# Block queue in fill order, an expert loop that starts before the dispatch ends, accumulating gathers, and the last product in 128-column matmuls

### What is the reference?

```python
x = L0_attn_x                                   # (4, 1024, 128) float32
xn = layernorm(x)
# gated linear recurrence over time, per batch and channel
gate_x, gate_a = sigmoid(block_diag(xn, ig)), sigmoid(block_diag(xn, ag))
log_a = -8.0 * gate_a * softplus(a_param); a = exp(log_a)
normed = xn * gate_x * sqrt(clip(1 - exp(2 * log_a), 1e-7))
p = clip(shifted(cumprod(a, axis=1)), 1e-7)
h = p * cumsum(normed / p, axis=1)
# mixture of 8 experts, 2 for each of the 4096 tokens
topv, topi = top_k(xn @ gate_w + gate_b, 2); probs = softmax(topv)
for e in range(8):
    we = sum(probs * (topi == e))
    y = (silu(((xn @ w1[e] + b1[e]) * (xn @ w2[e] + b2[e])) @ wg[e] + bg[e])) @ w3[e] + b3[e]
    out = out + we[..., None] * y
return x + h + out
```

### Which lines change?

Blocks are queued as they fill: after 3, 5 and 8 chunks VectorE appends the blocks that became full (at the end, all that hold rows) to an order of blocks, and TensorE spreads that order over the partitions. The rows of a block are brought once GpSimd has signalled that their chunks have landed, so the loop no longer waits for the whole dispatch; the recurrence scans begin at step 7. The clips and gated inputs of batches 1 to 3 move from ahead of the loop into it. Results are stored block by block by SP with plain DMAs; GpSimd adds x, and each token's two expert rows, into the accumulator with accumulating DMAs, a chunk at a time when its last block is stored, and writes the chunk out. The last product is three 128-column matmuls into one accumulation. VectorE gets new work ahead of the loop: the order, the places of the rows on the way back and the last block of each chunk.

```diff
--- before.py
+++ after.py
-EXTRA = 5
+EXTRA = 3
 ROW = P + EXTRA
...
-FIRST = 4
+FIRST = 7
 LAST = FIRST + NC
+LOOPED = FIRST + NC - BODY
+UPDATES = (3, 5, CHUNKS)
+KNOWN = tuple(max(0, 4 * n - 7) for n in UPDATES[:-1]) + (NBLK,)
+NEWEST = (6, 4, 7)
+NEW = sum(NEWEST)
...
+        def relay(pool, landed, u):
+            for n in range(landed, UPDATES[u]):
+                pool.wait_ge(s_disp[n], 16 * TOPK * CT)
+            if u == len(UPDATES) - 1:
+                pool.wait_ge(s_pads, 16 * (E + 1))
+            pool.wait_ge(s_table, 4 * (u + 1) + (u == len(UPDATES) - 1))
+            pool.sem_inc(s_ready, KNOWN[u] - (KNOWN[u - 1] if u else 0))
+            return UPDATES[u]
...
+            def bring_rows(at, k):
                 i = at.slot(k, RING)
-                sp.dma_start(xg[:, i, :, :], slots_at(row)).then_inc(s_xg[i], 16)
-            def bring(at, e, e_next, row):
+                sp.wait_ge(s_ready, at.plus(k + 1))
+                sp.sem_inc(s_known, 1)
+                of_block = base_of(coming, base_row, at.plus(k), SLOTS)
+                if at.has(k - 4):
+                    sp.wait_ge(s_xl, at.plus(k - 3))
+                sp.dma_start(xg[:, i, :, :], rows_at(slots_dram, of_block)).then_inc(s_xg[i], 16)
+            def bring(at):
                 if at.has(2):
-                    if at.has(-2):
-                        sp.wait_ge(s_xl, at.plus(-1))
-                    bring_rows(at, 2, row)
+                    bring_rows(at, 2)
+                if at.has(0):
+                    e, e_next = pair(at.plus(0))
                 if at.has(1):
                     i = at.slot(1, 2)
                     if at.has(-1):
...
+                if at.has(-3):
+                    if at.static and at.plus(-3) == 0:
+                        sp.wait_ge(s_clear, 16)
+                    i = at.slot(-3, RING)
+                    to = base_of(going, base_y, at.plus(-3), (NBLK - 1) * BLK)
+                    sp.wait_ge(s_y, at.plus(-2))
+                    sp.dma_start(rows_at(ys_dram, to), y[:, i, :, :]).then_inc(s_yst[i], 16)
                 if at.has(0):
                     i = at.slot(0, 2)
                     if at.has(-2):
                         sp.wait_ge(s_S2, at.plus(-1))
                     sp.dma_start(wgs[:, i, :].bitcast(F32),
                                  wt[:, bass.ds(e * (WREC // BREC) + 2 * PART, 2 * PART)].bitcast(F32)).then_inc(s_wg[i], 16)
-            cols, tops = experts(0), bases(0)
+                if at.has(-4):
+                    i = at.slot(-4, RING)
+                    sp.wait_ge(s_yst[i], at.quarter(-4) * 16 + 16)
+                    sp.sem_inc(s_stored, 1)
...
             for j in range(2):
...
-            sp.wait_ge(s_attn, 2 * NC + 1)
-            sp.dma_start(decay[:, 0:TOK].rearrange("p (c h) -> p c h", h=P), xr).then_inc(s_xback, 16)
-            for i in range(RING):
-                sp.wait_ge(s_scat[i], 16 * HALVES * ((NBLK + RING - 1 - i) // RING))
-            yr = ys_dram.rearrange("(k c p) h -> p k c h", k=TOPK, p=P)
-            for g in range(YCHUNKS):
-                for k, buf in enumerate((gx, xnT)):
-                    sp.dma_start(buf[:, g * YT * P:(g + 1) * YT * P].rearrange("p (c h) -> p c h", h=P),
-                                 yr[:, k, g * YT:(g + 1) * YT, :]).then_inc(s_yin[g], 16)
-            orr = out.rearrange("b (c p) h -> p (b c) h", p=P)
-            for g in range(YCHUNKS):
-                sp.wait_ge(s_sum, g + 1)
-                sp.dma_start(orr[:, g * YT:(g + 1) * YT, :],
-                             mult[:, g * YT * P:(g + 1) * YT * P].rearrange("p (c h) -> p c h", h=P)).then_inc(s_out, 16)
-            sp.wait_ge(s_out, 16 * YCHUNKS)
+                bring_rows(At(0, j), 0)
+            steps(sp, bring, range(0, FIRST), range(LOOPED, NBLK + 4))
...
-            scaled = pool.alloc_register("scaled")
-            pool.reg_mov(scaled, FIRST - 2)
-            def step(at):
-                if at.has(-3):
-                    if at.static:
-                        pool.wait_ge(s_y, at.plus(-2))
-                    else:
-                        pool.wait_ge(s_y, scaled)
-                        pool.reg_add(scaled, scaled, 1)
-                    for h in range(HALVES):
-                        g.indirect_dma_start(out=ys_dram, in_=y[:, at.slot(-3, RING), h, :], in_offset=None,
-                                             out_offset=bass.IndirectOffsetOnAxis(ap=idx[:, at.slot(-3, BODY), h:h + 1], axis=0),
-                                             bounds_check=YROWS - 1, oob_is_err=False)\
-                            .then_inc(s_scat[at.slot(-3, RING)], 16)
-            steps(pool, step, range(0, FIRST), range(LAST, NBLK + 3))
+                    if c == n * CT and n in UPDATES:
+                        landed = relay(pool, landed, UPDATES.index(n))
+            landed = relay(pool, landed, len(UPDATES) - 1)
+            xr = x.rearrange("b (c p) h -> p (b c) h", p=P)
+            orr = out.rearrange("b (c p) h -> p (b c) h", p=P)
+            acc = mult[:].rearrange("p (c h) -> p c h", h=P)
...
+            done = [pool.value_load(until[0:1, n:n + 1], min_val=1, max_val=NBLK) for n in range(CHUNKS)]
+            def add_x(n):
+                pool.wait_ge(s_h, (n + 1) * CT + 1)
+                part = slice(n * CT, (n + 1) * CT)
+                g.dma_start(acc[:, part, :], xr[:, part, :], accum_op=ALU.add).then_inc(s_sumx[n], 16)
+            def add_rows(n, k, before, sem_of):
+                pool.wait_ge(before, 16 if k == 0 else 16 * CT)
+                for c in range(n * CT, (n + 1) * CT):
+                    g.indirect_dma_start(out=acc[:, c, :], out_offset=None, in_=ys_dram,
+                                         in_offset=bass.IndirectOffsetOnAxis(ap=posy[:, c, k:k + 1], axis=0),
+                                         compute_op=ALU.add).then_inc(sem_of, 16)
+            def give(n):
+                pool.wait_ge(s_sum1[n], 16 * CT)
+                part = slice(n * CT, (n + 1) * CT)
+                g.dma_start(orr[:, part, :], acc[:, part, :]).then_inc(s_out[n], 16)
+            for n in range(CHUNKS + 1):
+                if n < CHUNKS:
+                    add_x(n)
+                    pool.wait_ge(s_stored, done[n])
+                    pool.sem_inc(s_chunk, 1)
+                    add_rows(n, 0, s_sumx[n], s_sum0[n])
+                if n >= 1:
+                    give(n - 1)
+                if n < CHUNKS:
+                    add_rows(n, 1, s_sum0[n], s_sum1[n])
+            for n in range(CHUNKS):
+                pool.wait_ge(s_out[n], 16)
...
-            for g in range(CHUNKS + 3):
+            for g in range(CHUNKS + 2):
                 if g < CHUNKS:
                     part = slice(g * CT, (g + 1) * CT)
                     eng.wait_ge(s_var, g + 1)
                     a.activation(std[:, part], mv[:, part, 1], ACT.Sqrt, bias=eps[:]).then_inc(s_std, 1)
+                if 2 <= g < CHUNKS + 2:
+                    to_xnT(g - 2)
                 if 1 <= g <= CHUNKS:
                     normalise(g - 1)
                 if 2 <= g < CHUNKS + 2:
-                    to_xnT(g - 2)
-                if g >= 3:
-                    split(g - 3)
+                    split(g - 2)
...
-                        eng.wait_ge(s_scat[at.slot(-6, RING)], at.quarter(-6) * (16 * HALVES) + 16 * HALVES)
+                        eng.wait_ge(s_yst[at.slot(-6, RING)], at.quarter(-6) * 16 + 16)
                     for h in range(HALVES):
-                        last = a.activation(y[:, at.slot(-2, RING), h, :], p_y[:, h * BLK:h * BLK + P], ACT.Copy,
+                        last = a.activation(y[:, at.slot(-2, RING), h, :], p_y[:, h * P:(h + 1) * P], ACT.Copy,
                                             scale=wsel[:, at.slot(-2, RING), h:h + 1])
-                    last.then_inc(s_yhi, 1)
+                    last.then_inc(s_y, 1)
...
+            def blocks_of(n, u, full):
+                eng.wait_ge(s_ranked, n)
+                own.mark(v.tensor_scalar(reach[:], count[:, n, :], float(0 if full else BLK - 1), None, ALU.add))
+                own.sync()
...
+                own.sync()
+            def enqueue(u):
+                if u == len(UPDATES) - 1:
+                    eng.wait_ge(s_ranked, CHUNKS)
+                    v.tensor_copy(pad_row[:], count[0:1, CHUNKS, :]).then_inc(s_padrow, 1)
+                blocks_of(UPDATES[u], u + 1, u < len(UPDATES) - 1)
+                n, was = NEWEST[u], reached[:, u, :]
+                order_u = order[:, 0:n, :]
...
+                    own.sync()
+                v.tensor_tensor(diag[:], ident[:, 0:NBLK].unsqueeze(1).broadcast_to((P, 3, NBLK)),
+                                col[:].unsqueeze(2).broadcast_to((P, 3, NBLK)), ALU.mult).then_inc(s_found, 1)
...
+            def table(u):
+                now = slice(KNOWN[u - 1] if u else 0, KNOWN[u])
+                eng.wait_ge(s_spread, u + 1)
```

(170 more changed lines are left out.)

212 lines of the change are left out of this document (105 added, 107 removed).

### What did one profiled run look like?

The page is one execution under the profiler, slowest core; times in us unless marked ns, Lnnn a source line. Parts: engine busy times, 40 slices in busy tenths (PEclk is TensorE's granted clock), DMA queues, the critical chain, the costliest instruction groups (busy, mean ns, idle before and its releaser), DMA issues.

```text
span 341.4 us, 6532 instructions
## 1 busy us (share of the span) xinstructions
PE 228.1 (67%) x1629; PEld 203.5 (60%) x1631; DVE 244.9 (72%) x887; ACT 207.2 (61%) x513; POOL 167.9 (49%) x176
## 2 busy tenths in 40 slices
PE   0343333564910817999999999999999999984000
PEld 0233333532400217999998999899999999983000
DVE  0655777756759503688998998889898999874364
ACT  0433333437799603778887888788887888873000
POOL 8327787777978710044444344444443444445200
PEclk9999999996985675999999999999999999997555
DMA  5911244441830145779886988598859987874399
GB/s 141 304 54 51 80 131 141 151 123 50 166 105 32 43 157 192 263 240 349 276 304 212 354 293 297 204 356 304 292 208 328 315 293 273 293 224 118 103 334 300
DMA packets 59969, 72.15 MB, mean 211 GB/s; under 512 B 12026, under 2 KB 46877, under 8 KB 59952
## 3 DMA queue, kind: packets, MB, share of 16 engines
q1 hardware_dynamic: 54624, 63.35, 56.8%
q0 software_dynamic: 4544, 8.57, 7.7%
q10 hardware_dynamic: 784, 0.05, 0.1%
HBM read 19.00 MB, written 12.79 MB: 93 GB/s over the span
## 4 chain that ended last, share of the span: by engine, by line
PE 47%; POOL 23%; issue 9%; DVE 7%; DMA 6%; ACT 3%; SPq 3%; ACTq 1%; DVEq 0%; POOLq 0%
POOL slot_rows L451 23%; PE bank L957 12%; PE bank L958 10%; PE bank L959 10%; PE bank L1002 7%; SPq L376 3%; PE bank L980 2%; PE bank L1004 2%; DMA xnT<-expert_rows 2%; DMA apar<-L_attn_a_param 2%; PE bank L1005 1%; ACT rows L576 1%; DMA expert_rows<-rows,idx 1%; PE bank L1010 1%; DVE zl L828 1%
## 5 line engine op out<-in xcount | busy, mean ns | idle before, releaser
L466 POOL DMA_INDIRECT expert_rows<-rows,idx x78 | 78.3, 1003 | 118.7 <-DVE rows L836 106.8
L451 POOL DMA_INDIRECT slot_rows<-rows,posu x64 | 79.7, 1245 | 28.6 <-issue 18.9
L957 PE MATMUL bank<-xh,w 128*128 128x256 f32 x156 | 48.9, 313 | 4.2 <-DVE xl L824 3.3
L957 PE MATMUL bank<-zh,wgs 128*128 128x256 f32 x156 | 47.4, 304 | 1.6 <-DVE zl L828 1.6
L576 ACT ACTIVATE rows<-bank,bst 128x256 f32<-128x256 f32 x78 | 32.8, 471 | 25.3 <-PE bank L959 25.3
L959 PE MATMUL bank<-xl,w 128*128 128x256 f32 x156 | 45.0, 289 | 0.0
L958 PE MATMUL bank<-xh,w 128*128 128x256 f32 x156 | 45.0, 289 | 0.0
L1002 PE MATMUL bank<-w3t,sh 128*128 x156 | 42.0, 335 | 4.0 <-DVE sl L841 2.1
L959 PE MATMUL bank<-zl,wgs 128*128 128x256 f32 x156 | 44.2, 283 | 0.0
L958 PE MATMUL bank<-zh,wgs 128*128 128x256 f32 x156 | 44.1, 283 | 0.0
L828 DVE TENSOR_TENSOR zl<-rows,zh 128x512 fp32r<-128x512 f32 x39 | 27.0, 693 | 18.9 <-ACT zh L581 18.9
(11 more groups left out here) (154 smaller groups left out, 575.0 us busy)
## 6 DMA issues: line engine op xcount, KB each, us to landing
w<-wt SPq DMA_DIRECT2D x39, 512.0 KB, 3.1
wgs<-wt SPq DMA_DIRECT2D x39, 512.0 KB
rows<-slot_rows SPq DMA_DIRECT2D x39, 133.0 KB
mult<-L_ffn_w SPq DMA_DIRECT2D x24, 128.0 KB, 3.7
rows<-L_attn_x SPq DMA_DIRECT2D x8, 256.0 KB, 6.6
mult<-L_ffn_wg SPq DMA_DIRECT2D x8, 256.0 KB, 3.7
gx<-expert_rows SPq DMA_DIRECT2D x4, 512.0 KB, 6.3
xnT<-expert_rows SPq DMA_DIRECT2D x4, 512.0 KB, 6.2
```

The lines of the kernel that those rows point to most:

```text
L451: g.indirect_dma_start(out=slots_dram, in_=rows[:, c, :], in_offset=None, out_offset=bass.IndirectOffsetOnAxis(ap=posu[:, c, k:k + 1], axi ...
L466: g.indirect_dma_start(out=ys_dram, in_=y[:, at.slot(-3, RING), h, :], in_offset=None, out_offset=bass.IndirectOffsetOnAxis(ap=idx[:, at.s ...
L957: t.matmul(dst, w_hi, hi, start=start, stop=False)
```

### What were the times without the change?

| what | value |
|---|---|
| median of 3 runs | 343.66 us |
| the profiled execution: time / span | 343.52 / 341.4 us |
| busy PE / PEld / DVE / ACT / POOL | 228.1 / 203.5 / 244.9 / 207.2 / 167.9 us |
| chain that ended last | PE 47%, POOL 23%, issue 9%, DVE 7%, DMA 6% |
| dispatch, L451 | 64 indirect DMAs, 1245 ns each, 18.9 us idle between them |
| scatter of results, L466 | 78 indirect DMAs, 1003 ns each |
| DMA queue q1 / q0 | 63.35 MB, 56.8% / 8.57 MB, 7.7% of 16 engines' span |

### What was predicted before the run?

It took GpSimd's dispatch to bound the start, PE the loop, then a tail without PE: 343.7 - 9 (start) + 17 - 4 (last product) - 9 (tail) = 338.7, say 339 us; range 322 to 356 us.

### Faster or slower?

Change in run time: +23.8%.

The changed kernel takes 423.82 us (median of 4 runs, 420.41 to 425.45) where the kernel before takes 344.07 us: a ratio of 1.2377, 95% interval 1.2264 to 1.249. The forecast was 339 us. The profiled execution has a span of 418.6 us, 77.2 us more than before.

What follows compares the result with a forecast made beforehand.

Steps and rivals of the forecast that it cites:

- The loop is bound by PE, and DMA is nearly full: Loop of the kernel before: 189 us with PE busy 177.67, so PE bounds it; DMA share already 0.80.
- The last product in three matmuls: 17 us more, 4 back: Loop: extra weight loads at 0.11 us add 17 us on PE; VectorE's lost addition of halves gives 4 us back.
- Start 9 us earlier: Before the loop: bound by ScalarE's preparation, ending near 116.3 us, not the last landing at about 125; 9 us less.
- The new work on VectorE: Queue work on VectorE: takes slack it has while it waits, so left out of the sum.
- Tail 18 us for 27: After the loop: last chunk's two rounds of gathers, landings and write partly pass under empty blocks; 9 us less.
- The other side: DMAs crowd each other and weights come late, 354 us: Loop: added DMA traffic makes weights 0.5 us late in 30 steps, 354 us; chance given for slower overall 0.23.

Runs made afterwards that it cites:

- the first experiment: The changed kernel with GpSimd issuing the accumulating DMA of x one chunk ahead, between the two rounds of gathers: 404.74 us, ratio 1.1787.

### Why was the prediction wrong?

The prediction said 339 us, with 322 to 356 as its range; the kernel takes 424 us. The main cause is the new way back of the experts' results, on two engines. On SyncE the store of each block and the register loads of each step made issuing the pace of the loop, which took 5.98 us a step for 4.54; on GpSimd the 64 accumulating gathers form a chain that starts at 229 us and ends with the kernel. Taking both away (no gathers, no stores) brought the time from 424 to 342.0 us, the time of the whole kernel before. So even then nothing of the forecast gain was left.

- "The loop is bound by PE, and DMA is nearly full." True of the kernel before, and so the loop was costed by what PE gains and loses. The failed step is that SyncE was not costed at all: its row is no engine row of the profile, and three register loads and a fifth DMA a step went in unpriced. In the chain of waits of the changed kernel one step of SyncE is 5.83 us of issues and loads, and in the whole loop SyncE waited 8.6 us for others where it had waited 46.9. The loop grew by 54.5 us, and the runs split it, in the order in which things were taken away: 5.3 us for the gathers beside the loop (227.13 to 221.87 us), 17.2 us for the register load of the store's address (221.9 to 204.7, bytes and waits unchanged), 12.3 us for the store itself with its bytes and waits (204.7 to 192.4), 7.1 us for the split product, measured on the kernel before. In another order the shares could differ, as one chain hides the other. Loading all registers eight steps at a time took 22 us off the loop.
- The clips and gated inputs that move into the loop on VectorE: no term of the sum. They did cost. The 12.6 us of the growth that are left do not stand at SyncE's other two loads: without gathers and stores SyncE waits 31.5 us in the loop. 11.5 us of them lie in the three groups of eight steps into which the clips and gated inputs were moved. A clip holds VectorE for 2.35 us, PE waits for the operand behind it, and that step takes 6.11 us where a plain one takes 4.65. This is read from the trace; no run isolated it, and beside a loop that SyncE paces part of it may be hidden.
- "The last product in three matmuls: 17 us more, 4 back", 13 net. Measured alone on the kernel before: 6.1 us (349.3 for 343.2). The first term was right: the last product of a block grew from 1.01 to 1.43 us, 0.42 x 39 = 16 us, with weight loads every 0.11 us, as read. The mis-sized term is what is taken back: the loop grew by 7.1 us, so some 9 us fell into time in which PE had waited, and not 4. The Trainium skill, TensorE: Matmul & The Clock Gate, section LDWEIGHTS (loading the stationary operand), gives columns / 1.2 ns for a load, which makes 107 ns for 128 columns by my estimate; the starts 0.11 to 0.12 us apart agree. The sign was right, the sum twice too large.
- "Start 9 us earlier." It moved by 0.4 us. The landing of the dispatch was indeed no longer waited for; but the last instruction of ScalarE's preparation starts at 126.2 us and not at 116.1, and the first block's rows wait for ScalarE. It is late because TensorE issues the gate matmuls behind the last spreading of the queue, for which VectorE was ready at 86 us; its mask of the last routing chunk came 8.8 us later than before (78.91 for 70.15). The new work on VectorE was said to lie in its slack and left out of the sum; it lay ahead of the one thing that the start then depended on. This is read from the chain; no run isolated it.
- "Tail 18 us for 27." It became 48 us. The price of a gather was taken from a scatter, 1.28 us, and is 1.84; but the larger error was to cost only the last chunk. All eight chunks go through one in-order engine, some 23.8 us each, and the first could not begin before 229 us, when its last block was stored: 8 x 23.8 = 190 us from there on pass the end of the loop, 370 us, by far. Of each chunk 5.3 us is a wait for x that is asked for too late; asked for one chunk ahead, it took the time from 424 to 404.7 us, and what stands behind the last step's input on VectorE from 58.7 to 38.3 us. Even so that is more than the 36.3 us of before: the gain that was forecast is not there.
- "The other side: DMAs crowd each other and weights come late, 354 us." The wrong mechanism for most of a real loss. Without gathers the step is still 5.84 us. Up to the first gather of the changed kernel it is 5.61 us at a DMA share of 0.61, below the 0.80 of before, so there it is not crowding that slows it. The gathers beside the loop cost 5.3 us, and 9.7 us with x asked for ahead (231.6 for 221.9 us of loop).

The two chains hide each other. Shortening the loop by 22 us alone gave 5.4 us, x ahead alone 19.1 us, both together 38 us; the first experiment alone would have put SyncE aside as a small cause.

### What carries over to other kernels?

The sequencer that issues the DMAs is an engine with a time per step: add up its issues and register loads, and compare that with the step of the engine that bounds the loop, before another DMA or a run-time address goes in. Work that moves into the loop needs a place on its engine where the bounding engine does not wait for what comes behind it. An address that can be counted from the loop's counter should not be loaded. Where work leaves a tail and goes beside the loop on an in-order engine, cost all of it, from the first moment that its data can be ready, and ask for the input of the next piece before the wait of this one.

### What did the runs show of the hardware?

- A register load on SyncE has no fixed price. In the changed kernel the load of one row address took 0.27 us at the least (median 0.28), that of one store address 0.87 us (median), and the load of two entries 0.74 us in the step shown. Eight at once took 1.67 us, but 0.53 us where the load began at entry 4, 12, 20 or 28 of its table; with the start one entry earlier the same table took 1.67 us.
- GpSimd needs 1.54 us in most cases (1.62 us in the mean of 64), and 0.30 us to the next, for an accumulating gather of 128 rows of 512 bytes; for a plain scatter of such rows it was 0.98 and 0.30 us (1.00 us in the mean of 78).
- fp32r matmuls of 128 columns, each with its own weights, followed each other at 0.11 us, nearly as far apart as those of 256 columns (0.12 us). Weight loads of the last product after the change:

```profile
190.27 0.19 PEld L1145 LDWEIGHTS bank<-w3t,sh 128*128 128x128 f32 x1
190.38 0.19 PEld L1146 LDWEIGHTS bank<-w3t,sl 128*128 128x128 f32 x1
190.50 0.19 PEld L1144 LDWEIGHTS bank<-w3t,sh 128*128 128x128 f32 x1
```
